# A graph network on one core: blocks of the first sum in seven units and a loop, layer tails in six parts, norm weights moved

### What is the reference?

```python
def _rmsnorm(v, w, b):
    inv = jax.lax.rsqrt(jnp.mean(v * v, axis=-1, keepdims=True) + EPS)
    return w * (v * inv) + b
# L0: 4 layers on x (6250 x 64), 206250 edges sorted by dst
    m = x[src] @ W.T + b
    s = x[dst] @ W.T + b
    logit = m @ Wa[:, :HIDDEN].T + s @ Wa[:, HIDDEN:].T
    a = jnp.exp(jax.nn.leaky_relu(logit, negative_slope=0.2))
    n = jax.ops.segment_sum(a, dst, num_segments=n_nodes)
    h = jax.nn.relu(x / jnp.where(n == 0.0, 1.0, n))
    x = _rmsnorm(h + x, nw, nb)
    y = jax.nn.relu(x @ hW.T + hb)
    x = _rmsnorm(x + y, hnw, hnb)
...
# L1: softmax over the edges of each node, then the weighted sum (the first sum)
    e = el[src] + er[dst] + rel_w[etype]
    a = e_exp / denom[dst]
    out = jax.ops.segment_sum(a[:, None] * nfeat[src], dst, num_segments=n)
...
# L2: twice relu(h @ W_root.T + segment_sum(h[src], dst) @ W_rel.T + b)
# L3: segment_sum(x[src] * edge_weights[:, None], tgt)  (the second weighted sum)
x = _layernorm(x + L0(x)); x = _layernorm(x + L1(x)); x = _layernorm(x + L2(x)); x = _layernorm(x + L3(x))
```

### What was edited?

The change has three parts.

- First sum, TensorE: the 49 blocks of the pair before come in sevens after each of the first seven units; units 8 to 15 are a hardware loop of two passes with four units each. The rows of slots and the turn of the next weights stand behind the loop. The second sum keeps its order.
- Layer tails: six parts of 10, 10, 10, 9, 6 and 4 tiles take the place of four of 14, 14, 12 and 9. The product with the hidden matrix is 128 columns wide, its other 64 columns being `x` itself through the identity. ScalarE does the relu of the product, and VectorE adds.
- Norms: VectorE writes the row scaled by its norm only. ScalarE multiplies by the weight and adds the bias as it copies the transposed rows; for the node-major copy of `X` the identity half of the product does so after the first norm, and VectorE itself, inside the next layer's picks, after the second. The steps that refine the root are fewer and shorter.

```diff
@@ -65,8 +65,11 @@
 HS = P // HC
 PART = 4
 EVERY = PART // 4
+FIRST = 8
+SLICE = 7
+BODY = 4
 STORES = [(0, 13), (13, 25), (25, 37), (37, NB)]
-MIXED = (NB - 1) // PART * EVERY + 1
+MIXED_OF = [NB // SLICE + 1, (NB - 1) // PART * EVERY + 1]
 NWT = -(-NDB // 4)
 NOROW = 100.0
...
@@ -82,9 +85,12 @@
 LEAST = 1.0e-37
 TINY = 1.1754944e-38
 ROOF = 3.0e19
+BIG = 1.0e37
 EPS = 1e-5
 ALL = [(0, NB)]
-PARTS = [(0, 14), (14, 28), (28, 40), (40, NB)]
+PARTS = [(0, 10), (10, 20), (20, 30), (30, 39), (39, 45), (45, NB)]
+WIDE = 10
+LATE = 8
 BY_PART = 2 * len(PARTS) - 2
 FAR = 1000000
...
         U = space[:, 25840:34988]
         xT = space[:, 34988:34988 + NP + WIN]
-        ident = sb("ident", [P, P])
+        ident_hid = sb("ident_hid", [P, LAYERS + 2, F])
+        ident = ident_hid[:, 0:2, :].rearrange("p a f -> p (a f)")
+        hidT = ident_hid[0:F + 1, 2:LAYERS + 2, :]
...
@@ -282,10 +290,14 @@
         psum = ctx.enter_context(nc.psum_tensor("psum", [P, 8, 512], F32))
         pb = [psum[:, i, :] for i in range(8)]
         tb = [pb[6], pb[7]]
+        def products_of(g):
+            lo, hi = PARTS[g]
+            return psum[:, 0:5, :].rearrange("p b (j x) -> p (b j) x", x=P)[:, WIDE * (g % 2):WIDE * (g % 2) + hi - lo, :]
+
         thirds = [psum[:, i, 0:3 * F].rearrange("p (k f) -> p f k", k=3) for i in range(2)]
 
...
+
+            def normed_xt(k, which, lo, hi):
+
+                for j in range(lo, hi, 4):
+                    n = min(4, hi - j) * P
+                    turned[0] += 1
+                    act.wait_ge(xt_psum, turned[0])
+                    nc.scalar.activation(xT[0:F, j * P:j * P + n], tb[(turned[0] - 1) % 2][0:F, 0:n], ACT.Identity,
+                                         bias=normT[:, which + 1, k:k + 1], scale=normT[:, which, k:k + 1]).then_inc(xt_copied, 1)
 
             copy_xt(0, NB)
...
@@ -725,8 +748,7 @@
 
                 rooted[0] += 1
                 act.wait_ge(var_ready, rooted[0])
-                nc.scalar.activation(small[:, 1, lo:hi], small[:, 0, lo:hi], ACT.Sqrt, bias=epsb[:, 0:1],
-                                     scale=1.0 / F).then_inc(std_ready, 1)
+                nc.scalar.activation(small[:, 1, lo:hi], small[:, 4, lo:hi], ACT.Sqrt, scale=1.0 / F).then_inc(std_ready, 1)
 
             def root_all():
...
@@ -750,13 +772,15 @@
                     root(*part)
                     if g:
                         root(*PARTS[g - 1])
-                    copy_xt(*part)
+                    normed_xt(k, 0, *part)
+                    act.wait_ge(part_psum, k * len(PARTS) + g + 1)
+                    nc.scalar.activation(V[:, part[0]:part[1], :], products_of(g)[:, :, F:P], ACT.Relu).then_inc(part_relu, 1)
                     if g and k < LAYERS - 1:
-                        copy_xt(*PARTS[g - 1])
+                        normed_xt(k, 2, *PARTS[g - 1])
                 square(*PARTS[-1])
                 root(*PARTS[-1])
                 if k < LAYERS - 1:
-                    copy_xt(*PARTS[-1])
+                    normed_xt(k, 2, *PARTS[-1])
             root_all()
             copy_xt(0, NB)
...
@@ -892,8 +916,8 @@
                 if g >= 2:
                     pe.wait_ge(part_read, k * len(PARTS) + g - 1)
                 for j in range(lo, hi):
-                    at = 2 * (g % 2) + (j - lo) // 8
-                    mm = nc.tensor.matmul(pb[at][:, (j - lo) % 8 * F:((j - lo) % 8 + 1) * F], xT[0:F + 1, j * P:(j + 1) * P], hidT[:, k, :],
+                    at = WIDE * (g % 2) + j - lo
+                    mm = nc.tensor.matmul(pb[at // 4][:, at % 4 * P:(at % 4 + 1) * P], xT[0:F + 1, j * P:(j + 1) * P], ident_hid[0:F + 1, 0:3 + k:2 + k, :],
                                           start=True, stop=True)
                 mm.then_inc(part_psum, 1)
...
@@ -1070,17 +1094,22 @@
             for n in range(1, 4):
                 carries(2 * LAYERS + n, back=int(n == 2))
 
-            def products_of_unit(n, i, h, k):
+            def products_of_unit(n, i, h, k, more=None):
 
                 u = i * (4 * GU) + (n * NDB * 2 * GU + h * 2 * GU + k + 1)
                 hot = i * (2 * HS) + (n * NDB * HS + h * HS + k // 2 + 1)
-                early = k if isinstance(i, int) and n + i + h == 0 else 2
+                early = k if n + i + h == 0 else 2
+                if more is not None:
+                    u = more * BODY + u
+                    hot = more * (BODY // 2) + hot
                 ring = (k // 2) % 2
                 if n == 0:
                     if k % 2 == 0:
                         pe.wait_ge(codes_ready, hot)
                     if early >= 2:
                         pe.wait_ge(adj_made, u - 2)
+                    if more is not None:
+                        pe.sem_inc(pe_ok, 1)
                     for c in range(UC):
                         col = (k % 2) * UC + c
                         mm = nc.tensor.matmul(psum[:, k % 2, c * NB:(c + 1) * NB], ohlo[:, ring, col // 2, :, col % 2],
@@ -1090,6 +1119,8 @@
                     pe.wait_ge(hot_ready, hot)
                 if early >= 2:
                     pe.wait_ge(wgt_made, u - 2)
+                if more is not None:
+                    pe.sem_inc(pe_ok, 1)
                 for c in range(UC):
                     col = (k % 2) * UC + c
                     for r in range(3):
...
+                    there = pb[7][:, (2 + b) * P:(3 + b) * P]
+                    mm = nc.tensor.matmul(there[0:F, :], slots2[:, h, b, :], spot[:, h, b, :], start=True, stop=True)
+                mm.then_inc(spotted, 1)
+
+            def before_blocks(n, i, h):
+
+                D = i * 2 + (n * NDB + h)
+                if n == 0 and 2 <= D + 1 < NDB:
+                    pe.wait_ge(pair_step, 5 * (D + 1) + 1)
+                pe.wait_ge(wgt_made, i * (4 * GU) + (n * NDB * 2 * GU + h * 2 * GU))
+                if n or 2 * i + h > 1:
+                    pe.wait_ge(rowt_ready, D - 1)
+
+            def blocks_of_pair(h, lo, hi):
+
+                for a in range(lo, hi):
+                    half = F * (a % 2)
+                    mm = nc.tensor.matmul(pb[6][half:half + F, 0:2 * P], X[:, a, :], A[:, 1 - h, a, :], start=(a < 2), stop=(a >= NB - 2))
+                if hi == NB:
+                    mm.then_inc(mixed, 1)
+
+            def rows_of_slots(n, i, h, put):
+
+                D = i * 2 + (n * NDB + h)
+                pe.wait_ge(rowt_ready, D)
+                if put:
+                    pe.wait_ge(summed, D - 1)
+                for b in range(2):
+                    mm = nc.tensor.matmul(pb[7][:, b * F:(b + 1) * F], rowT[:, 1 - h, b * P:(b + 1) * P], fold[:, :], start=True, stop=True)
+                mm.then_inc(slot_rows, 1)
+
+            def looped_pair(n, i, h, unit=True, mix=True, put=True):
+
+                for k in range(FIRST):
+                    if unit:
+                        products_of_unit(n, i, h, k)
+                    if put and k == 2:
+                        spots(n, i, h)
+                    if mix and k < NB // SLICE:
+                        if k == 0:
+                            before_blocks(n, i, h)
+                        blocks_of_pair(h, k * SLICE, (k + 1) * SLICE)
+                if unit:
+                    with pe.Fori(0, (2 * GU - FIRST) // BODY) as more:
+                        for k in range(FIRST, FIRST + BODY):
+                            products_of_unit(n, i, h, k, more)
+                if mix:
+                    rows_of_slots(n, i, h, put)
+                if n == 0 and 2 * i + h + 2 < NDB:
+                    turn_weights(2 * i + h + 2)
+
             def pair(n, i, h, unit=True, mix=True, put=True):
 
-                D = i * 2 + (n * NDB + h)
+                if n == 0:
+                    looped_pair(n, i, h, unit, mix, put)
+                    return
                 for k in range(2 * GU):
                     if unit:
                         products_of_unit(n, i, h, k)
                     if put and k == 2:
-                        pe.wait_ge(slots_copied, D - 1)
-                        pe.wait_ge(spot_ready, D - 1)
-                        for b in range(2):
-                            there = pb[7][:, (2 + b) * P:(3 + b) * P]
-                            mm = nc.tensor.matmul(there[0:F, :], slots2[:, h, b, :], spot[:, h, b, :], start=True, stop=True)
-                        mm.then_inc(spotted, 1)
-                    if mix and k < MIXED:
+                        spots(n, i, h)
+                    if mix and k < MIXED_OF[n]:
                         if k == 0:
-                            if n == 0 and 2 <= D + 1 < NDB:
-                                pe.wait_ge(pair_step, 5 * (D + 1) + 1)
-                            pe.wait_ge(wgt_made, i * (4 * GU) + (n * NDB * 2 * GU + h * 2 * GU))
-                            if n or not isinstance(i, int) or 2 * i + h > 1:
-                                pe.wait_ge(rowt_ready, D - 1)
+                            before_blocks(n, i, h)
```

(108 more changed lines are left out.)

### What does the profiler show before the change?

How to read it: one execution, slowest core, us unless ns; L and a number is a source line. 1 busy time by engine, 2 the same in 40 slices (tenths; PEclk the granted TensorE clock), 3 DMA queues, 4 the chain that set the end, 5 groups by cost and what they waited for, 6 DMA issues and landing times.

```text
span 4673.7 us, 227772 instructions
## 1 busy us (share of the span) xinstructions
PE 3853.2 (82%) x103291; PEld 3146.3 (67%) x103291; DVE 3633.6 (78%) x4577; ACT 1937.6 (41%) x2437; POOL 947.4 (20%) x810
## 2 busy tenths in 40 slices
PE   5631875949628589999999997998998799999996
PEld 4631774948628567777777776997998566666665
DVE  5974686786875899899899886555555999999996
ACT  5200102001010066666666664664664454554543
POOL 0565757744144061000000000000000000000000
PEclk8975695967858799999999998998998899999998
DMA  6743252633405311111111113553553000000000
GB/s 155 261 141 49 77 165 73 183 111 85 144 21 144 116 54 60 56 60 60 56 61 59 58 58 112 179 179 126 178 177 107 8 11 10 11 10 10 11 10 18
DMA packets 240238, 404.47 MB, mean 87 GB/s; under 512 B 110258, under 2 KB 167860, under 8 KB 239524
## 3 DMA queue, kind: packets, MB, share of 16 engines
q1 hardware_dynamic: 213928, 383.16, 26.4%
q0 software_dynamic: 25472, 10.79, 1.2%
q10 hardware_dynamic: 184, 0.08, 0.0%
HBM read 287.89 MB, written 110.03 MB: 85 GB/s over the span
## 4 chain that ended last, share of the span: by engine, by line
PE 68%; DVE 14%; issue 6%; POOL 4%; ACT 2%; DMA 1%; DVEq 0%; SPq 0%; ACTq 0%
PE psum L1125 19%; PE psum L1098 16%; PE psum L1165 13%; PE psum L928 11%; PE psum L1086 3%; DVE space L1655 2%; POOL heads_d L618 2%; POOL gath L626 2%; PE psum L896 1%; PE psum L870 1%; PE psum L884 1%; PE psum L1174 1%; DVE space L1435 1%; DVE V L1420 1%; PE psum L1009 1%
## 5 line engine op out<-in xcount | busy, mean ns | idle before, releaser
L782 ACT COPY space<-psum 128x784 f32<-128x784 f32 x1184 | 964.1, 814 | 671.2 <-PE psum L1098 669.8
L1098 PEld LDWEIGHTS psum<-space 64*128 64x128 bf16 x56832 | 827.9, 94 | 314.1 <-issue 157.2
L1098 PE MATMUL psum<-space 64*128 64x49 bf16 x56832 | 960.6, 184 | 88.8 <-DVE space L1655 43.2
L1125 PE MATMUL psum<-space,X 128*64 128x256 f32 x7252 | 1019.4, 392 | 3.4 <-ACT space L782 3.0
L1655 DVE TENSOR_TENSOR space<-space 128x2352 bf16<-128x2352 bf16 x592 | 814.1, 1375 | 0.0
L928 PE MATMUL psum<-table,space 128*128 128x56 bf16 x24300 | 682.1, 189 | 118.7 <-DVE space L1305 75.7
L928 PEld LDWEIGHTS psum<-table,space 128*128 128x128 fp8e4 x24300 | 667.6, 97 | 133.0 <-issue 116.5
L1647 DVE TENSOR_TENSOR space<-space,V 128x2048 bf16<-128x2048 bf16 x592 | 720.4, 1217 | 0.0
L1165 PE MATMUL psum<-space 128*128 128x192 bf16 x7252 | 628.4, 247 | 11.1 <-ACT space L815 11.1
L1302 DVE TENSOR_REDUCE space<-psum 128x1512 f32 (+1 forms) x300 | 518.6, 1731 | 144.0 <-PE psum L928 140.1
L1165 PEld LDWEIGHTS psum<-space 128*128 128x128 bf16 x7252 | 595.0, 98 | 36.8 <-issue 36.1
(11 more groups left out here) (286 smaller groups left out, 2915.7 us busy)
## 6 DMA issues: line engine op xcount, KB each, us to landing
space<-adj_d SPq DMA_DIRECT2D x148, 784.0 KB, 4.3
space<-onehots SPq DMA_DIRECT2D x240, 432.0 KB
adj_d<-space SPq DMA_DIRECT2D x222, 192.0 KB
onehots<-space SPq DMA_DIRECT2D x60, 432.0 KB, 3.3
space<-digit_rows SPq DMA_DIRECT2D x60, 378.0 KB
adj_d<-space SPq DMA_DIRECT2D x74, 208.0 KB
space<-cw_d SPq DMA_DIRECT2D x37, 160.0 KB, 2.3
cw_d<-space SPq DMA_DIRECT2D x4, 1184.0 KB, 13.2
```

Of the source, the lines that this page charges most:

```text
L782: nc.scalar.copy(A[:, h, :, b * P:(b + 1) * P].rearrange("p a (w s) -> p w a s", w=2)[:, :, :, c:c + UC], psum[:, 2 + 2 * (k % 2):4 + 2 * ...
L1098: mm = nc.tensor.matmul(psum[:, 2 + 2 * (k % 2) + w, c * NB:(c + 1) * NB], ohlo[lo:hi, ring, col // 2, :, col % 2], ohw[lo:hi, ring, r, co ...
L1125: mm = nc.tensor.matmul(pb[6][half:half + F, 0:2 * P], X[:, a, :], A[:, 1 - h, a, :], start=(a < 2), stop=(a >= NB - 2))
```

### What were the times without the change?

| | us |
|---|---|
| median of 3 runs | 4678.69 |
| lowest and highest | 4668.95, 4686.68 |
| the profiled execution's own time | 4675.53 |
| its span in the trace | 4673.7 |

### Did it help?

The kernel now needs 3.1% more time.

| | before | after |
|---|---|---|
| median, us | 4678.89 (8 runs) | 4826.94 (8 runs) |
| lowest and highest, us | 4668.95, 4687.14 | 4815.14, 4829.41 |
| span of the profiled execution, us | 4673.7 | 4818.1 |

The kernel after takes 1.0308 times as long, with a 95% interval of 1.0294 to 1.0323: 148 us slower. The forecast of 4712 us had the direction, but neither the size nor the range (4645 to 4760).

The account below looks back on a forecast made before the run. The prediction took the first sum as bound by TensorE and VectorE in turn, and the tails by gathers. +80 us there and -44 in the tails made +36, so 4712 us, range 4645 to 4760.

Parts of the forecast that it names:

- the chain of waits: First sum, last block to next pair's first one-hots: 1.1, four VectorE steps of 3.3 and 0.5, 14.8 us.
- what a group of seven costs: First sum: a unit with seven blocks takes 1.1 + 1.7 = 2.8 us, at 0.24 us a block.
- the rounding down: First sum: +2.7 us a pair, +97 over 36, taken as +80 because denser blocks may save some.
- what paces the tails: Layer tails: gathers of ends pace the work, 49 of them to 1352.3; the norm's last row comes 33 us later.
- Those 52 us: Layer tails: a last part of four tiles and fewer VectorE passes end each about 13 us earlier, four times: -52.
- the net -44 of the tails: Layer tails: -52 us, less about 8 given back by wider TensorE products and norm weights inside the picks.
- Small costs: Wider products on TensorE and the norm's weights applied inside the picks give about 8 us back.
- the strongest counter-case: First sum: seven blocks at 0.2 us each, pair 32.3 us (+24 in all); tails give 60; 4643 us; faster 0.2.
- The sum that agreed with the kernel before: First sum: the same reckoning for the kernel before gives 31.4 us a pair, against 31.64 measured.

### Why was the prediction wrong?

**The main cause.** In the first sum VectorE hands TensorE the one-hots of two units in one step, through a ring of two buffers. With four blocks of matmuls behind a unit TensorE needed 4.13 us for a step and VectorE 3.24. With seven blocks behind each of seven units TensorE needs 5.84 us for a step, and VectorE can only fill its two buffers and idle. Then the units without blocks come, TensorE would be quick, and VectorE's 3.24 us a step, four in a row, hold it up. The blocks and the one-hots are the same as before, but a pair takes the longer of the two in each phase: 35.3 us instead of 31.6 (1303.7 and 1166.0 us over 36.9 pairs). With this order alone the kernel took 4821.08 us against 4683.49; with the old order and all the rest of the change it took 4688.43. VectorE's waits for TensorE grew from 106.5 to 243.7 us in the first sum. With rows of six blocks instead of seven the loss was half as large (+68.6 us). With one operation of VectorE left out the same packed order took 54.9 us less, which it could not have done had TensorE alone been the limit. A part of the loss is the odd length of the rows, an estimated 55 of the 137.6 us; the working is below.

**Right: the mechanism and the direction.** The prediction walked the chain of waits from the last group of seven to the next pair's first one-hots, 14.8 us, and came to 34.3 us a pair. The trace has this phase as it was described, from the start of unit seven's matmuls at 2335.53 to the end of the first one-hots at 2350.12, 14.6 us. The prediction had the rest of the pair too short.

**Wrong in size: what a group of seven costs, and the rounding down.** The prediction took 2.8 us for a unit with seven blocks, from 0.24 us a block, a price read from rows of four. Two such units took 5.84 us, 2.92 each; over seven units that is 0.84 us a pair, or about 31 us in all. On top, the worked sum of +97 us was lowered to +80 on the hope that blocks in a longer row would be denser. 97 and 31 make 128 of the 137.7 us measured; the other 10 stay open.

Longer rows were denser only with an even count. TensorE's rows of one, four, six and seven blocks, all at the full granted clock (start us, us; a block is two matmuls; the first two are from the kernel before, then the one with sixes, then the kernel after):

```profile
2331.48 0.65 PE L1125 MATMUL psum<-space,X 128*64 128x256 f32 x2
2323.22 1.08 PE L1125 MATMUL psum<-space,X 128*64 128x256 f32 x8
2336.69 1.51 PE L1126 MATMUL psum<-space,X 128*64 128x256 f32 x12
2327.81 1.94 PE L1156 MATMUL psum<-space,X 128*64 128x256 f32 x14
```

From four to six, two blocks add 0.43 us, and the seventh alone adds 0.43 again. So a unit with six took 2.50 us (4.99 for two), less than 1.1 + 6 x 0.24, and a unit with seven took 2.92, more than 1.1 + 7 x 0.24. In the program even and odd blocks go to the two column halves of the array, and seven leave one without a partner. The Trainium skill, "TensorEngine Tiling (Array Packing)", section Key Properties, says that tiles work independently and can load and multiply in parallel. The traces agree: a block costs 0.24 us in a row of four while one of its matmuls lasts 390 ns on average, and the block without a partner adds as much as two. If the seventh block cost half of 0.43, seven rows would save 1.5 us a pair, which makes the estimate of 55 us over 36.9 pairs. It is worked out from these rows; no run had longer rows of an even count. The loss of 68.6 us with sixes has no odd row but the single block that the kernel before has too, and so is the packing's own.

**Wrong in the rule: what paces the tails.** The prediction took the gathers of ends as the pace of a layer's tail, so that a last part of four tiles would end it 13 us earlier, four times. Those 52 us, and with them the net -44 of the tails, did not come. The last row of the norm was written 33.6 us after the last gather was issued (1357.73 to 1391.31), as it had been 33.2 us before (1352.35 to 1385.52). A part's product needs its norm, its second norm needs the product, and VectorE takes the parts in order, so a round trip through three engines sets the pace. The chain that ended last in the fourth tail of the kernel after, over one part of ten tiles (start us, us, what):

```profile
1348.90 0.84 DVE X L1477
1349.74 0.04 issue
1349.79 1.93 PE psum L894 x8
...
1351.74 1.24 ACT space L719 x2
...
1353.02 4.65 PE psum L920 x20
1357.69 0.71 ACT V L777
1358.43 0.82 DVE V L1669
```

With the norm's steps that follow, the next part's row is written at 1361.65, 12.75 us after this one, and the gathers, which are issued every 1.25 us, are all issued by 1357.73 + 0.95. From the first part on, the whole tail takes 74.6 us (1316.73 to 1391.31); the old one with four parts took 76.1 (1309.46 to 1385.51). The shorter passes paid for the two extra trips, and that was all: six parts with the old norms made the kernel slower by 16.7 us; six parts with the new norms left it at 1.0006 times the old time (0.9995 to 1.0018), where -44 us had been forecast. The hint stood in the profile before: the first norm's rows of the four parts were written 17.8, 17.6 and 15.7 us apart, and VectorE waited for gathers only 18.7 us in that tail, all at its first two parts.

**Small costs, as forecast.** The norm's weight and bias inside the picks cost little: the three picks that have them took 147.6, 147.8 and 147.4 us against 144.6, 147.8 and 145.1, read from the first reduction of a pick to the layer's logits. In the last tail VectorE also waits for a load of `x` that its new addition needs early: its first part starts 51.4 us after the logits (1265.30 to 1316.73) where it was 48.2 (1261.30 to 1309.46).

**What the strongest counter-case got wrong.** It had blocks at 0.2 us in a row of seven and 60 us from the tails, and so a faster kernel at 4643 us. A row of seven took 1.94 us, 0.28 a block, and the tails gave nothing.

**How the miss adds up.** The forecast was +36 us, the measured change +148. The tails account for 44 of the difference, the rounding for 17 and the price of a unit with seven for 31; about 20 us stay unassigned, half of them in the sum. The 4712 us are 36 above the profiled execution (4675.53), while 36 above the median would have been 4715; this changes nothing in the outcome.

**Not the cause.** The loop in TensorE's program: with units 8 to 15 written out the kernel took 4844.17 us, and 4821.08 with the loop. Nor the tails and norms: with the old order of the sum and everything else changed the kernel took 1.0006 times the old time.

### What carries over to other kernels?

- Where two engines feed each other through a short ring, work that only one of them has belongs spread evenly. Count a step for each engine in each phase, and add up the larger of the two: here TensorE's busy share stayed at 82% and VectorE's fell from 78% to 75% while the time grew.
- Before a pipeline is cut into more parts, look whether a part waits for a transfer or for the part before it. If the spacing of the parts exceeds the spacing of the transfers, a smaller last part ends nothing sooner; the fixed steps of a trip are only paid more often.
- A price per block that was read from rows of four holds for rows of four. The sum that agreed with the kernel before (31.4 against 31.64 us a pair) had not tested it on seven, and should not have been lowered by a hope that no row carried. Where work alternates between two halves of the array, count it in twos.

### What did the runs show of the hardware?

The granted clock of TensorE was 1.00 in the sum before the change, on average from 1700 to 2800 us. After it the mean of the same stretch was 0.95; in many pairs it fell to 0.50 (1.2 GHz) in the units without blocks: after a stretch with TensorE busy 2.94 of 5 us it was 0.50 for the next 3 us, and 0.94 in the microsecond behind them. By the Trainium skill, "TensorE: Matmul & The Clock Gate", section What's actually happening, half rate is the default state and the one that follows idleness. The trace agrees in that the fall follows a stretch with gaps; the engine wasn't idle in it, though, and the longest gap there was 0.83 us. It cost little here: in the packed order alone, VectorE waited 4.8 us in all for the turned weights, the one wait that is new behind this phase, and at half rate TensorE's two units without blocks take as long as VectorE's step, 3.24 us (2346.46 to 2349.70). That is read from the traces; no run took the fall away by itself.

The same program ahead of the sum doesn't end at the same time in each execution: with old tails the sum began at 1641.0 us in one trace and at 1648.9 in another. Differences of that size between two single traces say nothing about the tails; the medians do.
